# The last two key and value projections of a context pass are moved behind its last weighing

**Profiler page.** One profiled execution on the slowest core, in us unless ns is written; L12 is line 12 of the kernel. 1 busy time (PEld: TensorE's weight loads), 2 busy tenths in 40 slices (PEclk: granted clock), 3 DMA queues, 4 the chain that ended last, 5 costly groups with the idle time before them and its releaser, 6 DMA issues.

```text
span 3091.0 us, 58371 instructions
## 1 busy us (share of the span) xinstructions
PE 3032.3 (98%) x20521; PEld 2468.7 (80%) x20521; DVE 2154.8 (70%) x3659; ACT 1750.7 (57%) x3146; POOL 818.6 (26%) x322
## 2 busy tenths in 40 slices
PE   7999999999999999999989999999999999999999
PEld 6888888888688888888758888888886588888854
DVE  5677676765488888888768888888885365555351
ACT  4455454543344444444247777777773199999622
POOL 4787787872043343333200000000000000000000
PEclk9999999999999999999999999999999999999999
DMA  7555555545676666666554444444443677777664
GB/s 278 180 202 184 188 202 180 206 169 206 226 210 183 197 188 186 200 186 194 161 178 114 120 106 110 114 120 112 104 108 109 222 178 187 187 187 187 192 219 155
DMA packets 471324, 535.58 MB, mean 173 GB/s; under 512 B 227552, under 2 KB 329952, under 8 KB 458272
## 3 DMA queue, kind: packets, MB, share of 16 engines
q1 hardware_dynamic: 471200, 533.99, 57.9%
HBM read 377.88 MB, written 156.01 MB: 173 GB/s over the span
## 4 chain that ended last, share of the span: by engine, by line
PE 94%; DVE 3%; ACT 1%; DMA 1%; issue 1%; POOL 0%; SPq 0%; DVEq 0%; ACTq 0%
PE banks L93 17%; PE banks L92 17%; PE banks L94 17%; PE banks L1721 9%; PE banks L2350 7%; PE banks L2364 6%; PE banks L1707 5%; PE banks L368 2%; PE banks L447 2%; PE banks L575 1%; PE banks L627 1%; PE banks L578 1%; PE banks L1732 1%; PE banks L914 1%; PE banks L405 0%
## 5 line engine op out<-in xcount | busy, mean ns | idle before, releaser
L945 POOL TENSOR_TENSOR rnorm<-sumsq,minus_half 128x32 f32<-128x32 f32 (+1 forms) x196 | 670.4, 3432 | 179.4 <-DVE sumsq L1002 169.2
L92 PE MATMUL banks<-w,col_parts 128*128 128x512 f32 x1568 | 612.9, 391 | 0.0
L94 PE MATMUL banks<-w,col_parts 128*128 128x512 f32 x1568 | 610.8, 390 | 0.0
L93 PE MATMUL banks<-w,col_parts 128*128 128x512 f32 x1568 | 610.4, 389 | 0.0
L278 POOL TENSOR_TENSOR norm_rstd<-norm_spread,minus_half 128x1 f32<-128x1 f32 x15 | 8.3, 555 | 1591.7 <-DVE norm_spread L251 1528.4
L2421 ACT ACTIVATE probs<-banks 128x1024 f32<-128x1024 f32 x392 | 400.3, 1026 | 21.4 <-PE banks L2350 1.7
L2400 DVE CAST keysT<-turned 64x2048 fp32r<-64x2048 f32 x196 | 239.3, 1221 | 175.2 <-PE banks L2364 172.1
L94 PEld LDWEIGHTS banks<-w,col_parts 128*128 128x128 f32 x1568 | 294.3, 188 | 61.6
L93 PEld LDWEIGHTS banks<-w,col_parts 128*128 128x128 f32 x1568 | 294.5, 188 | 59.9
L92 PEld LDWEIGHTS banks<-w,col_parts 128*128 128x128 f32 x1568 | 294.4, 188 | 59.7
L1721 PE MATMUL banks<-probsT,value_parts 128*128 128x512 f32 x1176 | 327.4, 410 | 0.0
(11 more groups left out here) (411 smaller groups left out, 5132.5 us busy)
## 6 DMA issues: line engine op xcount, KB each, us to landing
weight_ring<-in_weights SPq DMA_DIRECT2D x98, 1024.0 KB, 4.8
rows<-in_ctx_rows SPq DMA_DIRECT2D x196, 256.0 KB, 3.1
narrow_keys<-turned SPq DMA_DIRECT2D x98, 512.0 KB, 3.0
grouped_keys<-turned SPq DMA_DIRECT2D x392, 128.0 KB, 2.1
keysT<-grouped_keys SPq DMA_DIRECT2D x56, 896.0 KB, 6.5
turned<-narrow_keys SPq DMA_DIRECT2D x196, 256.0 KB, 4.0
raw_cols<-in_ctxT_chunks SPq DMA_DIRECT2D x194, 256.0 KB, 3.3
narrow_values<-values SPq DMA_DIRECT2D x98, 272.0 KB, 2.1
```

Source lines behind the costliest of these rows:

```text
L92: nc.tensor.matmul(out, short(sh), short(mh), start=start, stop=False)
L93: nc.tensor.matmul(out, short(sh), short(ml), start=False, stop=False)
L94: return nc.tensor.matmul(out, short(sl), short(mh), start=False, stop=stop)
L945: nc.gpsimd.tensor_tensor(rnorm[p][:, :], sumsq[p][:, :], core.minus_half[:, 0:heads], ALU.pow).then_inc(c.sem("rnorm_ready"), 1)
```

**Starting point.**

| what | value |
|---|---|
| time, median of 3 runs | 3092.64 us (3089.07 to 3093.55) |
| profiled execution, its time and its span | 3092.7 us, 3091.0 us |
| TensorE busy, whole span | 3032.3 us (98%) |
| VectorE, ScalarE, GpSimd busy | 2154.8, 1750.7, 818.6 us |
| share of the chain that ended last: TensorE, VectorE | 94%, 3% |
| 1495 to 1509 us: TensorE, VectorE busy of 14.00 us | 14.00, 12.91 us |
| 1509 to 1520 us: TensorE, VectorE busy of 11.00 us | 11.00, 4.39 us |
| 1520 to 1535 us: TensorE, VectorE busy of 15.00 us | 13.99, 9.05 us |
| granted TensorE clock from 1490 to 1575 us | 1.00 |
| GpSimd's split of one chunk's rows (L940) | 1294 ns on average, 98 times |

**Reference program.**

```python
    x = x + _L1_xattn_ref(_layernorm(x, axis=-1), ctx_2048, mask_BxS2_bk0)
    x = x + _L1_attn_ref(_layernorm(x, axis=-1), L1_attn_W_in, L1_attn_b_in, L1_attn_W_out, L1_attn_b_out, L1_attn_gamma, L1_attn_beta)
    ...
    x = x + _L2_xattn_ref(_layernorm(x, axis=-1), ctx_2048, mask_1xSxS2_ff0, L2_xattn_Wq, ...)

    def _L1_xattn_ref(hidden_states, memory_tokens, memory_mask):
        scores = jnp.einsum('bsd,bmd->bsm', hidden_states, memory_tokens) * scale
        scores = jnp.where(memory_mask[:, None, :], scores, neg_inf)
        attn = jax.nn.softmax(scores, axis=-1)
        readout = jnp.einsum('bsm,bmd->bsd', attn, memory_tokens)
        ...
    def _L1_attn_ref(X, W_in, b_in, W_out, b_out, gamma, beta):
        Xn = _layernorm(X, gamma, beta)
        Q, K, V = jnp.split(Xn @ W_in + b_in, 3, axis=-1)
        A = jnp.sum(_cos_sim(_rotary(K)) * _cos_sim(_rotary(V)), axis=-2)
        return ((0.5 * A + 0.5)[:, None, :] * Q) @ W_out + b_out + X
    def _L2_xattn_ref(...):
        k = _rmsnorm(encoder_hidden_states @ Wk + bk, kn_w)
        v = encoder_hidden_states @ Wv + bv
        ...
```

**Change tried.** Chunks 96 and 97 of the second pass are projected after the group's weighing instead of before it. Their rows are loaded into the two column buffers once the last column is split, and are split and weighed with the rest. The sum into `x` no longer waits for the stores; the first load of `L2_xattn`'s keys waits for them. The side work on the two chunks (bias, squares, power, norm, high and low parts, turn, stores) moves into `l1_attn`, between its own steps, and its tiles are kept until then. The `keep_busy` ahead of `l1_attn`'s second norm's transposes goes from 34 to 10. GpSimd's last two groups are written out behind its loop.

```diff
+def tiles_of_keys(core, heads):
+    ...
 def sweep_stage(core, ready, parts, key_tiles, qT, ..., late=0, ...)
+        def in_time(g):
+            return PER - late if isinstance(g, int) and g == GROUPS - 1 else PER
+        def rows_of(p, n):
+            if isinstance(n, int) and n >= CHUNKS - late:
+                return cols[n % 2].rearrange("p c n -> p (c n)")
+            return rows[p][:, :]
 # SyncE
+            def load_late_rows(m):
+                sp.wait_ge(c.sem("col_lo_ready"), CHUNKS)
+                sp.dma_start(rows_of(m % 2, m), core.dram["ctx_rows"][m]).then_inc(...)
+                    if isinstance(n, int) and n == CHUNKS - PER:
+                        for m in range(CHUNKS - late, CHUNKS):
+                            load_late_rows(m)
 # TensorE
-                for k in range(PER):
+                for k in range(in_time(g)):
                     ...
+                    project_both(b, g, k)
                 for k in range(PER):
                     weigh_chunk(g, k)
+                for k in range(in_time(g), PER):
+                    project_both(b, g, k)
 # GpSimd
+            def step(b, g):
+                for k in range(PER):
+                    ...
+                        row_lo(p, n, k)
+                    if k < in_time(g):
+                        power(p, n)
 # ScalarE
+                    if k < in_time(g):
+                        square_keys(p, n)
+                    if isinstance(n, int) and n >= CHUNKS - late:
+                        act.wait_ge(c.sem(f"late_rows_landed_{n % 2}"), 16)
                     ...
+                    nc.scalar.copy(short(row_parts[:, 0, k, :]), rows_of(p, n)).then_inc(c.sem("row_hi_ready"), 1)
+                    if k <= in_time(g) and not (isinstance(n, int) and n == 0):
                         key_hi(1 - p, n - 1)
+                    if k < in_time(g):
+                        copy_values(p, n)
 # l1_xattn
-            after(dve, passed, *stored)
+            after(dve, passed)
 # l1_attn
-                      operands=gain_landed, busy=34)
+                      operands=gain_landed, busy=10, second=1)
+        # VectorE: add_bias of both chunks; ScalarE: copy_values of both; SyncE: store_values of both
...
+            pe.wait_ge(c.sem("keys_copied"), CHUNKS)
+            pe.wait_ge(c.sem("values_stored"), CHUNKS)
             nc.tensor.matmul(ps[3][:, :], weight[:, :], y[:, :], start=True, stop=True)
...
                 act.wait_ge(*c.at("squares_made", j + 1))
+                later["square"](*LAST[j])
...
+            for j in range(2):
+                later["power"](*LAST[j])
...
+                if j == 0:
+                    later["spread"](*LAST[0])
...
             add_bias(2)
+            later["spread"](*LAST[1])
...
         turned = turn(core, [c.at("gated", 1)], y, xgT, DC, scale=0.5, busy=(1, 1))
+        # VectorE: norm of both chunks, then turn of both; ScalarE: key_hi of both
         core.x_ready = project_down(core, turned, xgT, downs, add_to_x(core))
+        # SyncE: store_keys of both
 # l2_xattn, SyncE
+                after(sp, *core.stored)
                 for n in range(KEY_SLOTS):
                     load_grouped_keys(core, sp, keysT, n)
```

More of the change, by code:

```diff
@@ L754, in split_weights, with sweep_stage @@
     return c.at("sweep_weights_low", len(units))
-def sweep_stage(core, ready, parts, qT, units, heads, store, values_out, bias=None, own_kT=None, own_v=None, seen=None,
+def tiles_of_keys(core, heads):
+    value = VALUE if heads == NARROW else D // heads
+    return core.scratch(square=[P, D], keys0=[P, D], keys1=[P, D], key_parts=[P, 2 * D], turned0=[P, 2 * D],
+                        turned1=[P, 2 * D], values0=[P, heads, value], values1=[P, heads, value], sumsq0=[P, heads],
+                        sumsq1=[P, heads], rnorm0=[P, heads], rnorm1=[P, heads])
+def sweep_stage(core, ready, parts, key_tiles, qT, units, heads, store, values_out, bias=None, own_kT=None, own_v=None, seen=None, late=0,
                 queries=None, turn_queries=None, choose=None, chosen=None, ahead=0):
@@ L767, in sweep_stage @@
     value = VALUE if narrow else width
+    square, keys0, keys1, key_parts, turned0, turned1, values0, values1, sumsq0, sumsq1, rnorm0, rnorm1 = key_tiles
     with core.scratch(rows0=[P, D], rows1=[P, D], row_parts=[P, 2, PER, D], q_parts=[P, 2, DC, P], probs=[P, 2, TILE],
[L769 to L776, removed]
+                      probT_parts=[P, 2, GROUP], own_p=[P, P if own_kT is not None else 1],
+                      unseen=[P, GROUP if seen is not None else 1], top=[P, 1], neg0=[P, 1], neg1=[P, 1],
+                      decay0=[P, 1], decay1=[P, 1], part0=[P, 1], part1=[P, 1], total=[P, 1]) as (
+        rows0, rows1, row_parts, q_parts, probs, probT_parts, own_p, unseen, top, neg0, neg1, decay0, decay1, part0,
+        part1, total,
     ):
@@ L805, in scores_at @@
             return ahead if isinstance(g, int) and g == 0 else 0
+        later = {}
         @c.on(nc.sync)
@@ L812, in load_rows @@
                     "a p d -> (a p) d")).then_inc(c.sem(f"rows_landed_{p}"), 16)
+            def load_late_rows(m):
+                sp.wait_ge(c.sem("col_lo_ready"), CHUNKS)
+                sp.dma_start(rows_of(m % 2, m), core.dram["ctx_rows"][m]).then_inc(
+                    c.sem(f"late_rows_landed_{m % 2}"), 16)
             def load_cols(p, m):
@@ L820, in store_keys, with store_values @@
                 store(sp, turned[p], g, k, c.sem(f"keys_out_{p}"))
+            def store_values(p, n):
+                sp.wait_ge(c.sem("values_stored"), n + 1)
+                sp.dma_start(values_out[bass.ds(n, 1)].rearrange("a p n -> (a p) n"),
+                             values[p][:, :, :].rearrange("p h d -> p (h d)")).then_inc(c.sem(f"values_out_{p}"), 16)
             def load_seen(b, g):
@@ L831, in step @@
                     n, p = g * PER + k, (b + k) % 2
[L832 to L836, removed]
+                    if k < in_time(g):
+                        store_values(p, n)
+                    if k <= in_time(g) and not (isinstance(n, int) and n == 0):
                         store_keys(1 - p, *((g, k - 1) if k else (g - 1, PER - 1)))
-                    if there_is(n, 2):
+                    if there_is(n, 2 + late):
                         sp.wait_ge(c.sem("row_lo_ready"), n + 1)
                         load_rows(p, n + 2)
+                    if isinstance(n, int) and n == CHUNKS - PER:
+                        for m in range(CHUNKS - late, CHUNKS):
+                            load_late_rows(m)
                     if there_is(n, PER + 2):
@@ L855, in _ @@
             over_sweep(sp, step, 3)
-            store_keys((CHUNKS - 1) % 2, GROUPS - 1, PER - 1)
+            if late == 0:
+                store_keys((CHUNKS - 1) % 2, GROUPS - 1, PER - 1)
+            later["store_values"], later["store_keys"] = store_values, store_keys
         @c.on(nc.tensor)
@@ L866, in project, with project_both @@
                 return last
+            def project_both(b, g, k):
+                n, p = g * PER + k, (b + k) % 2
+                wait_count(pe, c.sem("keys_copied"), n - 1)
+                project(b, g, k, 0, keys_bank[p]).then_inc(c.sem("keys_product"), 1)
+                wait_count(pe, c.sem("values_stored"), n - 1)
+                project(b, g, k, 1, values_bank[p]).then_inc(c.sem("values_product"), 1)
             def weigh_chunk(g, k):
@@ L897, in step @@
                     pe.wait_ge(c.sem("col_lo_ready"), g * PER + PER)
-                for k in range(PER):
-                    n, p = g * PER + k, (b + k) % 2
+                for k in range(in_time(g)):
                     if k == scores_at(g):
                         score(g)
[L903 to L907, removed]
+                    project_both(b, g, k)
                     if k == 0 and scores_at(g):
@@ L931, in _ @@
             over_sweep(pe, step)
-            pe.wait_ge(c.sem("keys_copied"), CHUNKS)
-            pe.wait_ge(c.sem("values_stored"), CHUNKS)
+            if late == 0:
+                pe.wait_ge(c.sem("keys_copied"), CHUNKS)
+                pe.wait_ge(c.sem("values_stored"), CHUNKS)
         @c.on(nc.gpsimd)
@@ L939, in row_lo @@
                 pool.wait_ge(c.sem("row_hi_ready"), n + 1)
-                nc.gpsimd.tensor_tensor(short(row_parts[:, 1, k, :]), rows[p][:, :], row_parts[:, 0, k, :],
+                nc.gpsimd.tensor_tensor(short(row_parts[:, 1, k, :]), rows_of(p, n), row_parts[:, 0, k, :],
                                         ALU.subtract).then_inc(c.sem("row_lo_ready"), 1)
@@ L946, in power @@
                                         ALU.pow).then_inc(c.sem("rnorm_ready"), 1)
-            with pool.Fori(0, GROUPS // 2) as i:
-                for b in range(2):
[L950 to L954, removed]
+            def step(b, g):
+                for k in range(PER):
+                    n, p = g * PER + k, (b + k) % 2
+                    if not narrow:
```

(112 more changed lines are left out.)

**Estimate beforehand.** VectorE's chain behind a store was taken to bound the end before, TensorE after. The terms 9.4 - 0.6 - 1.5 - 0.4 gave a gain of about 7 us and a forecast of 3085.6 us, within 3081.5 to 3089.2.

**After the run.** New time over old: 0.9975, so close to no change.

The changed kernel took 3080.22 us (median of 8 runs, 3078.28 to 3087.62) against 3090.57 us for the kernel before in the same series. The ratio is 0.9975, with a 95% interval of 0.9964 to 0.9987: 7.7 us faster (0.0025 x 3090.57), with 4.0 to 11.1 us as the interval. The two medians alone lie 10.35 us apart, but the runs spread over 6.7 us before and 9.3 us after, so the ratio is what is used here. In a second series of the unaltered change it was 0.9979 (0.9969 to 0.9988), 6.5 us.

The account below looks back on a forecast made before the run.

Parts of the forecast that it names:

- What bounds the end before is VectorE's chain behind a store, and after the change TensorE's queue: Ahead of the second norm's transposes in l1_attn: VectorE's serial chain ends last before, TensorE after, with transposes near 1517.2.
- the prediction had 1510.6: Time at which VectorE's norms ahead of those transposes were expected to end, the sum into x following near 1504.
- The weighing waits about 2 us for the last rows: On TensorE the weighing starts near 1495.3, waits about 2 us in all behind GpSimd and ScalarE, and ends near 1502.
- The transposes come 9.4 us earlier: Second norm's transposes in l1_attn: 1502 plus 10.9 for projections plus 4.4 for zeros, near 1517.2 instead of 1526.63.
- `l1_attn` gives back 2.5 us: Side work moved into l1_attn costs 0.6, 1.5 and 0.4 us of the 9.4 us gained.
- 1.5 at the closing sum: Two norms, subtractions and turns take over 5.2 us in a 5.26 us gap, so l1_attn's closing sum starts 1.5 us later.
- 0.6 for two reductions: Two reductions of the squares fit VectorE's gaps in l1_attn but for about 0.3 us each.
- 0.4 for GpSimd's power: A power on GpSimd in l1_attn may hold up a VectorE step by some tenths, counted as 0.4 us.
- the sum of 7 us: Net gain of the whole kernel: 9.4 - 0.6 - 1.5 - 0.4, about 7 us.

**Why the prediction was right in sum, and where its steps missed.**

The main cause of the gain is that the projections of two chunks, 10.9 us of work, stand on TensorE where zeros stood that only waited for VectorE. From the value copy of chunk 95 to the transposes of `l1_attn`'s second norm it takes 31.30 us before and 25.77 or 22.84 us after the change, in two traces each; with all 34 calls of zeros put back into the changed kernel the gain was gone (ratio 1.0009, interval 1.0000 to 1.0019), and with the store wait taken away and fewer zeros, but no projection moved, there was none (0.9997, 0.9987 to 1.0006). How much of the 7.7 us comes from further on, where the two kernels' traces also differ, is open (last point below).

- *What bounds the end before is VectorE's chain behind a store, and after the change TensorE's queue.* Right. The sum into x went from 1519.67 to 1504.66, and the transposes now follow the zeros without idle time, 8.4 us after VectorE had finished the norm (1511.90; the prediction had 1510.6).
- *The weighing waits about 2 us for the last rows.* Nearly right: 0.32 and 2.16 us, in sum 0.5 us more. GpSimd's split of chunk 96's rows (1496.88 to 1498.16) ran beside VectorE's normalising of chunk 95, which took 1.47 us where it had taken 0.68, and ScalarE's high part of the last rows stands behind that.
- *The transposes come 9.4 us earlier.* This is the step that failed. Measured from the value copy of chunk 95 they came 5.5 us earlier in one trace and 8.5 in the other. What it left out is the clock: in the first trace TensorE ran at 1.2 GHz behind the 2.16 us wait (0.50 from 1503 to 1506), in the second at 2.4 GHz behind the same wait, and 2.9 us lie between the two. Of the 0.9 us missing in the second trace, 0.5 are the longer waits. The Trainium skill (TensorE: Matmul & The Clock Gate, Part 1: The HAM clock gate) says that the array's clock falls to 1.2 GHz after idle time; the first trace agrees, the second shows that a wait of this size need not do it. With the wait cut to 0.72 us, by taking the high part of the last rows sooner, the stretch was 21.44 us.
- *`l1_attn` gives back 2.5 us: 1.5 at the closing sum, 0.6 for two reductions, 0.4 for GpSimd's power.* Mis-sized: 1.3 us from the transposes to the closing sum (19.17 to 20.46), all of it at the sum, which starts as the last turn ends. The reductions and the power cost nothing: from the transposes to the step that multiplies the queries by the sum over tokens it takes 13.14 us, 13.22 before.
- Not foreseen: TensorE's idle time ahead of the next norm's transposes grew from 0.40 to 1.80 us by the later sum, and in three of five traces half clock followed; then `l1_ffn` took 11.8 to 12.0 us instead of 10.4.
- Not foreseen, and open: the stretch behind that, from `l1_ffn`'s closing sum to the first transposes of probabilities in `L2_xattn`, took 39.2 and 39.4 us before and 34.5 to 35.5 in four traces of the change with few zeros, but 37.8 with 34 zeros, and 36.8 with no projection moved, in a kernel that was no faster. Two things vary in it. One is a load (bv) that the next attention's first step waits for: it landed 9.0 and 8.0 us after its issue before, 8.9 with 34 zeros and 8.0 with no projection moved, and 7.0 to 7.5 us in the four others; in all eight traces the first transposes of the queries start 8.15 or 8.16 us behind the step that waits for it. The other is the clock: where TensorE had waited 3.05 to 4.11 us for those transposes (the first four of these traces), it takes 8.1 to 9.5 us from them to the next transposes of queries, at a granted clock of 0.68 to 0.80; where it had waited 2.12 to 2.59 us (the four others), 6.52 us at 1.00. Why the load lands sooner, and whether the change does it, was not found; the two traced executions of the kernel before were 2 to 5 us above its medians.

So the sum of 7 us met the measured 7.7 and 6.5 us in part by luck, as steps missed both ways: 0.9 to 3.9 us too much at the transposes and some 1.5 us lost in `l1_ffn` were offset by a give-back smaller by 1.2 us and by about 4 us in the open stretch. Up to `l1_ffn`'s closing sum the two pairs of traces show a net gain of 2.6 and 5.8 us, and in the open stretch 3.7 and 4.6. From the value copy to the end of that stretch the traces give 100.0 and 100.2 us before, 93.7 and 89.9 after. The forecast of 3085.6 us (3081.5 to 3089.2) started from 3092.64; in the series of the result the kernel before took 3090.57 and the changed one 3080.22, just under the range, while the ratio times 3092.64 is 3084.9.

**What to carry to other kernels.**

Zeros that keep an engine busy through a serial chain mark a place where deferred real work can stand at little cost (here 10.9 us of projections, with 1.3 us given back in `l1_attn`); first ask whether the chain or the work will then end last. Here the work does: VectorE was ready 4.1 and 1.8 us before the ten calls of zeros that were left even began (1511.90 and 1515.98, 1510.82 and 1512.65, in the two traces), so these 4.5 us now stand in the path themselves, and leaving them out might save up to about 4 us more, an estimate from these rows that no run tried. Taking away a wait alone may give nothing, if a load behind it is next: with the wait for the stores taken away and fewer zeros, but no projection moved, 3.8 us at the sum into x became 1.96 us at the transposes, and no difference in time was seen. Before moving work ahead of a consumer, follow the operand through every engine's queue: one copy on ScalarE standing behind unrelated work made most of the 2.16 us wait, which fell to 0.72 us with the copy taken first.

**What was unexpected of the hardware.**

The same wait of 2.15 or 2.16 us on TensorE was followed by half clock (1.2 GHz) in two of three traces, and one of 1.80 us in three of five; a short wait on this engine thus has a price that varies between executions. VectorE's product of two operands took 1.47 instead of 0.68 us beside a GpSimd subtraction of 1.28 us, and 1.47 us in every one of the five traces with the projections moved. The Trainium skill (GPSIMD Engine Reference, 8. Key points) says that GpSimd shares its SBUF interfaces with VectorE, with contention for VectorE instructions that read two inputs from SBUF; this trace agrees, as the product ended 0.56 us behind the subtraction (1498.72 and 1498.16).
